# A graph-attention layer on eight cores: front, middle and end of the kernel reordered across the engines

### What is the reference?

```python
def reference(x, adj, W_gcn, W_att, a_att):          # x 4096x128 f32, adj 4096x4096 i32
    h = maximum(layernorm(x), 0.0)
    logx = logmap0(h)                # arccosh(max(h[:,:1],1+1e-7)) * h[:,1:] / |h[:,1:]|
    tmp = concat([0, logx[:, 1:] @ W_gcn])
    h_in = logmap0(proj(expmap0(tmp)))
    h = h_in @ W_att
    e = h @ a_att[:F] + (h @ a_att[F:]).T
    att = softmax(where(adj > 0, e, -9e15), axis=1)
    emb = proj(elu(att @ h))
    out = expmap0(sigmoid(logmap0(emb)))
    return x + out
```

### What was edited?

`high(g+1)` on ScalarE now runs before the squares and the eviction of group g, and `keep_zT(g)` follows the squares of the same group. The first three groups run on VectorE without look-ahead. The first batch's columns get a pause of 16 steps before the lengths are needed, instead of pauses of 6 and 4 later. The squares of groups 6 and 7 go to VectorE, and most of the second batch's columns are taken up only in the masks of groups 2 and 3. TensorE takes the sums for the mean and the first aggregation before the last group's transposes. Groups 3 and 5 (`THIRD`) get their correction from ScalarE, with three products for each of their tiles instead of two. The mean row goes from VectorE to ScalarE and GpSimd. The adjacency is issued group by group as the high halves are made, and the weights come one group later. The scale of 2^8 on z is dropped. The low halves stay on VectorE, as a plain subtraction. In the epilogue ScalarE takes the exponential straight from PSUM with the reciprocal as its scale, the copies `m` and `h` of VectorE go, and GpSimd's second power has 4 elements per partition instead of 8.

```diff
...
-ADJ_AFTER = 4
-WEIGHTS_AFTER = 1
+WEIGHTS_AFTER = 2
+
+
+EDGES = (0, 2, 1, 1, 1, 1, 1, 1)
...
-THIRD = ()
+THIRD = (3, 5)
+
+
+EARLY = 3
+
+
+DVE_SQUARES = (6, 7)
...
-            pool.wait_ge(x_in[ADJ_AFTER], 16)
-            for n in range(GROUPS):
+            pool.memset(th[:, :, 0], COMPLETE).then_inc(th_set, 1)
+
+            def edges(n):
+
                 pool.dma_start(raw[:, group(n), :].rearrange("p t i -> p (t i)"), adj[n]).then_inc(adj_in[n], 16)
 
-            for b in range(2):
+            def split_c(b):
                 pool.wait_ge(c_ready, b + 1)
                 q = batch(b)
                 step(pool.tensor_scalar(cs[:, q], c[:, q], C_SCALE, None, ALU.mult))
                 step(pool.tensor_copy(csplit[:, q, 0], cs[:, q]))
                 pool.tensor_tensor(csplit[:, q, 1], cs[:, q], csplit[:, q, 0], ALU.subtract).then_inc(c_split, 1)
 
+            def mean_terms(turn):
+
+                pool.wait_ge(mW_kept, turn + 1)
+                step(pool.tensor_copy(mWb[:, 0, :], mW[0][:, :]))
+                step(pool.tensor_tensor(mW[1][:, :], mW[0][:, :], mWb[:, 0, :], ALU.subtract))
+                step(pool.tensor_copy(mWb[:, 1, :], mW[1][:, :]))
+                step(pool.tensor_tensor(mW[2][:, :], mW[1][:, :], mWb[:, 1, :], ALU.subtract))
+                pool.tensor_copy(mWb[:, 2, :], mW[2][:, :]).then_inc(mW_ready, 1)
+
             def powers(turn):
-                pool.wait_ge(s1_ready, turn + 1)
-                pool.wait_ge(act_s1_ready, turn + 1)
-                step(pool.tensor_scalar(invl[:, :], s1[:, :], LEAST_SQUARE, None, ALU.max))
-                pool.tensor_tensor(invl[:, :], invl[:, :], power[:, 1, :], ALU.pow).then_inc(invl_ready, 1)
-                pool.wait_ge(y4_ready, turn + 1)
-                pool.tensor_tensor(nn[:, :, :], y4[:, :, :], power[:, :, :], ALU.pow).then_inc(nn_ready, 1)
-
+                pool.wait_ge(Xs_ready, turn + 1)
+                pool.tensor_tensor(invl[:, :], Xs[:, :], power[:, 1, :], ALU.pow).then_inc(invl_ready, 1)
+                pool.wait_ge(s2_ready, turn + 1)
+                pool.tensor_tensor(nn[:, :], s2[:, :], power[:, 0, :], ALU.pow).then_inc(nn_ready, 1)
+
+            n = 0
+            for g in range(GROUPS):
+                if g == GROUPS - 2:
+                    split_c(0)
+                pool.wait_ge(zhi_ready, g + 1)
+                for _ in range(EDGES[g]):
+                    edges(n)
+                    n += 1
+            split_c(1)
+            mean_terms(0)
...
             def high(g):
                 act.wait_ge(z_ready, (g + 1) * GT)
-                act.activation(zhi[:, group(g), :], z[:, group(g), :], ACT.Copy,
-                               scale=Z_SCALE).then_inc(zhi_ready, 1)
+                act.activation(zhi[:, group(g), :], z[:, group(g), :], ACT.Copy).then_inc(zhi_ready, 1)
 
             def keep_zT(g):
                 act.wait_ge(zT_made, g + 1)
@@ -266,12 +296,16 @@
                 act.activation(zT[:, g % 2, :], pZT[g % 2], ACT.Copy).then_inc(zT_ready, 1)
 
             def squares(g):
+                if g in DVE_SQUARES:
+                    return
                 for t in range(g * GT, (g + 1) * GT):
                     last = act.activation(zsq[:, t, 1:F], z[:, t, 1:F], ACT.Square, accum_out=s[:, t:t + 1])
...
             def lengths(b):
-                act.wait_ge(s_ready, PARTS[b + 1])
+                act.wait_ge(s_ready, sum(g not in DVE_SQUARES for g in range(PARTS[b + 1])))
+                if b == 1:
+                    act.wait_ge(dve_s_ready, 1)
...
+            def mean_row(turn):
+                act.wait_ge(mean_made, turn + 1)
+                act.activation(mcol_junk[:, :], pMean, ACT.Copy, accum_out=mcol[:, :]).then_inc(mcol_ready, 1)
+                act.wait_ge(mW_made, turn + 1)
+                act.activation(mW[0][:, :], pMW, ACT.Copy).then_inc(mW_kept, 1)
+
+            high(0)
             for g in range(GROUPS):
-                high(g)
+                if g + 1 < GROUPS:
+                    high(g + 1)
+                if g == SPLIT:
+                    logarithms(0)
+                squares(g)
                 if g == SPLIT + 1:
-                    logarithms(0)
-                if g:
-                    keep_zT(g - 1)
-                if g == SPLIT:
-                    roots(0)
-                squares(g)
-                if g == SPLIT - 1:
-                    lengths(0)
-                if g == 1:
+                    weights_of(0)
+                keep_zT(g)
+                if g == 2:
                     act.wait_ge(w_in, 16)
                     act.activation(wsq_junk[:, :], wg_s[:, 1:1 + PROBES], ACT.Square,
                                    accum_out=wsq[:, :]).then_inc(wsq_ready, 1)
-                if g == SPLIT + 2:
-                    weights_of(0)
-            keep_zT(GROUPS - 1)
+                if g == SPLIT - 1:
+                    lengths(0)
+                    roots(0)
...
-            for g in range(3, GROUPS):
-                corrections(g)
+            corrections(3)
             for b in range(2):
                 act.wait_ge(probed, PARTS[b + 1])
-                act.activation(probe_sq[:, batch(b), :], pProbe[b][:, :, TERMS:COLS], ACT.Square,
-                               scale=1.0 / Z_SCALE).then_inc(probe_squared, 1)
+                act.activation(probe_sq[:, batch(b), :], pProbe[b][:, :, TERMS:COLS], ACT.Square).then_inc(
+                    probe_squared, 1)
+            for g in range(SPLIT, GROUPS):
+                corrections(g)
+                if g == SPLIT:
+                    mean_row(0)
 
             def finish(turn):
                 act.wait_ge(summed, turn + 1)
                 for t in range(OWN):
                     act.activation(aggS[:, t * P:(t + 1) * P], pAgg[:, t * P:(t + 1) * P],
                                    ACT.Copy).then_inc(agg_ready, 1)
-                for half in range(2):
-                    tiles = slice(half * HALF, (half + 1) * HALF)
-                    act.wait_ge(m_ready, 2 * turn + half + 1)
-                    act.activation(m[:, tiles, :], m[:, tiles, :], ACT.Exp).then_inc(ex_ready, 1)
+                for t in range(OWN):
+                    act.wait_ge(rden_ready, 2 * turn + t // HALF + 1)
+                    act.activation(m[:, t, :], pOut[t // HALF][:, t % HALF, :], ACT.Exp,
+                                   scale=rden[:, t:t + 1]).then_inc(ex_ready, 1)
...
             def low(g):
                 dve.wait_ge(zhi_ready, g + 1)
-                dve.scalar_tensor_tensor(zlo[:, group(g), :], z[:, group(g), :], Z_SCALE, zhi[:, group(g), :],
-                                         ALU.mult, ALU.subtract).then_inc(zlo_ready, 1)
+                dve.tensor_tensor(zlo[:, group(g), :], z[:, group(g), :], zhi[:, group(g), :],
+                                  ALU.subtract).then_inc(zlo_ready, 1)
...
+                for _ in range(16 if b == 0 else 0):
+                    yield
...
-                for _ in range(6 if b == 0 else 0):
-                    yield
...
-                for _ in range(4 if b == 0 else 0):
+                for _ in range(2 if b == 0 else 0):
...
+            def mean_of(g):
+                step(dve.tensor_tensor(nmean[:, group(g)], stats[:, group(g), 1], stats[:, group(g), 4], ALU.add))
+                dve.tensor_scalar(nmean[:, group(g)], nmean[:, group(g)], -0.5, None, ALU.mult).then_inc(mean_ready, 1)
+
+
+            for g in range(EARLY):
+                for t in range(g * GT, (g + 1) * GT):
+                    last = statistics(t)
+                step(last)
+                mean_of(g)
+                for _ in centre(g):
+                    pass
+                if g:
+                    low(g - 1)
+            prepare()
+            for t in range(EARLY * GT, (EARLY + 1) * GT):
                 last = statistics(t)
             step.start(last)
-            for g in range(GROUPS):
+            for g in range(EARLY, GROUPS):
                 q, after = group(g), range((g + 1) * GT, min((g + 2) * GT, TILES))
                 if g == SPLIT:
                     between = columns(0)
                 step.end()
                 step.start(dve.tensor_tensor(nmean[:, q], stats[:, q, 1], stats[:, q, 4], ALU.add))
                 next(between, None)
-                if g:
-                    for t in after[:GT // 2]:
-                        statistics(t)
-                        next(between, None)
+                for t in after[:GT // 2]:
+                    statistics(t)
+                    next(between, None)
                 step.end()
                 dve.tensor_scalar(nmean[:, q], nmean[:, q], -0.5, None, ALU.mult).then_inc(mean_ready, 1)
                 next(between, None)
-                if g:
-                    for t in after[GT // 2:]:
-                        last = statistics(t)
-                        next(between, None)
-                    if after:
-                        step.start(last)
```

(214 more changed lines are left out.)

47 lines of the change are left out of this document (16 added, 31 removed).

### Where does the old version spend its time?

How to read it: one execution, slowest core, us unless ns; L and a number is a source line. 1 busy time by engine, 2 the same in 40 slices (tenths; PEclk the granted TensorE clock), 3 DMA queues, 4 the chain that set the end, 5 groups by cost and what they waited for, 6 DMA issues and landing times.

```text
span 82.7 us, 1098 instructions; the slowest of 8 cores (80.1 to 82.7 us)
## 1 busy us (share of the span) xinstructions
PE 38.1 (46%) x290; PEld 21.0 (25%) x290; DVE 56.8 (69%) x280; ACT 31.8 (38%) x115; POOL 10.8 (13%) x27
## 2 busy tenths in 40 slices
PE   0000083634615144226859999956998590000000
PEld 0000082533413133214213454422352180000000
DVE  0491739999659770994699999999936569818250
ACT  4135007799786959179505000000000123394100
POOL 5000099100000330000003000000000000323500
PEclk9999999999999999999999999998589999655555
DMA  1959934999999999999000000000000000000011
GB/s 19 241 145 282 337 117 73 145 121 162 153 151 158 164 162 174 184 180 200 16 0 0 4 0 0 0 8 0 0 0 0 0 0 0 0 8 0 8 65 65
DMA packets 2888, 6.92 MB, mean 84 GB/s; under 512 B 320, under 2 KB 832, under 8 KB 2880
## 3 DMA queue, kind: packets, MB, share of 16 engines
q0 software_dynamic: 1152, 4.19, 32.5%
q1 hardware_dynamic: 1584, 2.49, 10.3%
q10 hardware_dynamic: 144, 0.13, 0.5%
HBM read 10.75 MB, written 0.26 MB: 133 GB/s over the span
## 4 chain that ended last, share of the span: by engine, by line
DVE 43%; PE 16%; ACT 12%; issue 11%; DMA 8%; POOL 3%; SPq 1%; POOLq 1%; DVEq 0%; ACTq 0%
DMA sb_xs<-x 8%; DVE sb_arena L514 7%; ACT sb_zT L266 7%; DVE sb_zlo L521 7%; PE bank L797 6%; DVE sb_z L379 5%; DVE sb_arena L385 4%; PE bank L764 3%; DVE sb_stats L374 3%; POOL sb_nn L241 2%; PE bank L773 1%; ACT sb_arena L270 1%; DVE sb_h L648 1%; POOL sb_invl L239 1%; DVE sb_m L644 1%
## 5 line engine op out<-in xcount | busy, mean ns | idle before, releaser
L764 PE MATMUL bank<-sb_id,sb_arena 128*128 128x128 f16 x64 | 8.2, 310 | 13.9 <-DVE sb_arena L385 13.8
L797 PE MATMUL bank<-sb_arena 128*128 128x512 f16 x32 | 11.8, 468 | 2.5 <-DVE sb_arena L514 2.5
L374 DVE BATCH_NORM_STATS2 sb_stats<-sb_xs 128x6 f32<-128x128 f32 x32 | 7.7, 281 | 5.6 <-DMA sb_xs<-x 5.6
L797 PE MATMUL bank<-sb_arena,sb_zlo 128*128 128x512 f16 x32 | 10.7, 452 | 0.9 <-DVE sb_zlo L521 0.9
L514 DVE TENSOR_SCALAR sb_arena<-sb_raw,sb_whi 128x512 f16<-128x512 bf16 x32 | 10.2, 344 | 0.2
L259 ACT ACTIVATE sb_arena<-sb_z 128x512 f16<-128x512 f32 x8 | 5.0, 628 | 13.5 <-DVE sb_z L379 13.5
L764 PEld LDWEIGHTS bank<-sb_id,sb_arena 128*128 128x128 f16 x64 | 6.4, 143 | 14.6 <-issue 10.4
L270 ACT ACTIVATE sb_arena<-sb_z 128x127 f32<-128x127 f32 x32 | 9.3, 295 | 0.0
L521 DVE SCALAR_TENSOR_TENSOR sb_zlo<-sb_arena,sb_delta 128x128 f16<-128x128 f16 x32 | 9.0, 343 | 0.0
L334 ACT ACTIVATE sb_aggS<-bank 128x128 f32<-128x128 f32 x4 | 0.8, 283 | 21.1 <-PE bank L797 21.1
L773 PE MATMUL bank<-sb_probe,sb_zT 128*128 128x26 bf16 x64 | 3.1, 184 | 12.3 <-ACT sb_zT L266 12.3
(11 more groups left out here) (131 smaller groups left out, 58.5 us busy)
## 6 DMA issues: line engine op xcount, KB each, us to landing
sb_raw<-adj POOLq DMA_DIRECT2D x8, 512.0 KB, 17.9
sb_xs<-x SPq DMA_DIRECT2D x7, 256.0 KB, 7.0
sb_w_all<-weights SPq DMA_DIRECT2D x1, 257.0 KB, 5.5
out<-sb_res SPq DMA_DIRECT2D x2, 128.0 KB, 2.3
sb_xs<-x ACTq DMA_DIRECT2D x1, 128.0 KB, 2.7
sb_xs<-x SPq DMA_DIRECT2D x1, 128.0 KB, 2.5
```

Of the source, the lines that this page charges most:

```text
L374: return dve.bn_stats(stats[:, t, :], xs[:, t, :])
L764: last = pe.transpose(pZT[g % 2][:, n * P:(n + 1) * P], split[:, g * GT + k, half, :], id16[:, :])
L797: return pe.matmul(pAgg[:, :], features, edges, start=start, stop=stop)
```

### How long did it take before?

| | |
|---|---|
| time, median of 3 runs | 83.92 us (82.85 to 84.01) |
| profiled execution | 84.5 us, span of its slowest core 82.7 us |
| spans of the cores | 80.1 to 82.7 us |
| VectorE busy | 56.8 us (69%) |
| TensorE matmul busy | 38.1 us (46%) |
| ScalarE busy | 31.8 us (38%) |
| GpSimd busy | 10.8 us (13%) |
| chain that ended last | VectorE 43%, TensorE 16%, ScalarE 12%, issue 11%, DMA 8% |

### What happened to the run time?

The edit saved 10.7% of the run time.

The changed kernel takes 74.75 us (median of 4 runs, 74.49 to 74.84) against 83.9 us before: ratio 0.893, 95% interval 0.885 to 0.900, 9.2 us less. Some executions fall into a slower state of the chip; the medians of the changed kernels and all ratios are taken without them. The profiled execution's slowest core has a span of 72.9 us, with 72.1 to 72.9 us over the cores.

The account below looks back on a forecast made before the run. No engine was taken as full in the front, VectorE as the limit from 41 to 57 us, then TensorE's backlog. Gains of 4 + 1.3 + 1.4 = 6.7 us took 83.9 to 77.2 us, range 74.8 to 80.5.

Parts of the forecast that it names:

- 4 us ahead of the masks: Front: high halves ahead, the pauses and the later second batch remove most of VectorE's 4.3 us standing; masks begin 4 us earlier.
- 1.3 us in the middle: Middle: correction and mean-row work leaves VectorE, TensorE pays for added products and becomes the limit; only 1.3 us taken.
- 1.4 us in the epilogue: Epilogue: dropped m and h operations and GpSimd's smaller power together counted as 1.4 us of the gain.
- TensorE's product for the maximum: Front, 31 to 41 us: VectorE stands while this product sits behind a group's transposes and probes; no separate size.
- The squares moved to VectorE: Front: eight squares on VectorE give back about 1.7 us of the gain.
- 1.9 us for two groups of corrections: Middle: four correction operations take 0.93 us on VectorE, so two groups off it save 1.9 us.
- 1.5 us for the mean row: Middle: six chained operations of about 0.29 us each leave VectorE, saving some 1.5 us more.
- eight more products: Middle: TensorE pays about 2.1 us for them, judged by 47 products being busy 6.1 us in 8 us.
- TensorE would become the limit: Middle: with VectorE relieved and products added, TensorE sets the pace, so only 1.3 us is taken from this stage.
- The 0.6 us for the dropped copies: Epilogue: m and h operations, 0.6 us a pair, go; PSUM exponentials and combining operations replace them; 0.6 us saved.
- The 0.8 us from the smaller power: Epilogue: GpSimd's power of 4 elements takes 1.04 us against 1.74, and the operation ahead goes: 0.85 us saved.
- The strongest way to the other side: Masks of group 4: late last transposes delay lengths and weights; with late adjacency and half clock, about 85.8 us.

### Why was the prediction right, and where it was not?

The forecast was 77.2 us, range 74.8 to 80.5, as the sum of 4 us ahead of the masks, 1.3 us in the middle and 1.4 us in the epilogue. Measured were 74.75 us, at the lower edge of the range: the direction was right, and the gain of 9.2 us is larger than the 6.7 forecast. By the traces of the slowest cores the three stages gave 3.6, 5.4 and 0.7 us, so two came out smaller than forecast and the middle 4 us larger; that the total still lies at the edge of the range owes something to luck.

**The main cause** is the order of VectorE's own instructions ahead of the masks. Starting from the changed kernel with ScalarE's and TensorE's front orders undone (74.26 us), undoing VectorE's order as well gave 79.82 us, 5.6 us slower. Its first mask then came at 39.1 us, later than the 37.3 us of the kernel before, as that run kept eight squares more on VectorE; the front's net gain is the 3.6 us by which the first mask is earlier in the changed kernel. What was not tried is VectorE's old order together with the new orders of ScalarE and TensorE: whether these would have taken out part of the same waits is open. The second cause is work taken off VectorE in the middle: with the mean row and the corrections of two groups put back the changed kernel took 78.39 us, 3.6 us slower (3.1 by the ratios to the kernel before on the same chip). The epilogue gives 0.7 us by the traces.

**Ahead of the masks, the size was right and the reason half wrong.** The prediction took 4 us from three things: high halves ahead on ScalarE, the pauses, and the later second batch. The first mask came 3.6 us earlier, with eight squares more on VectorE ahead of it. But ScalarE's order alone undone cost 0.3 us (75.04 us), and the second batch taken up at once, with the last group's transposes ahead of the aggregation, cost nothing (74.73 us). The prediction also named TensorE's product for the maximum, which sits behind a group's transposes and probes. So it does in the trace before, where VectorE stood 2.7 us for it, but with TensorE's order put back together with ScalarE's the wait stayed away (74.26 us). What counts is how much other work VectorE has in its queue ahead of the instruction that waits. With the old pauses it came to the maximum ahead of group 7's centring and stood 2.7 us; with the new ones it asks behind that centring and the first square. The first three groups are done one after the other, and the second wait for x (2.3 us before on the slowest core, 0.3 to 1.9 on the others) is gone. Waits of 1.0 us for the root and 0.5 us for the logarithm vanish as well. VectorE's waits ahead of the first mask, the first load's included, add up to 6.4 us with its new order and 12.0 us with the old one, which is the whole 5.6. The pauses, the first groups' order, the probe vector's place and the weights' were undone together, and which of them cures which wait was not tried. The Trainium skill, in "PSUM — Partial Sum Buffer", section "Engine vs sequencer instructions", says that VectorE's queue is strictly first in, first out; the trace agrees, the 2.7 us being idle time of VectorE with the centring of group 7 still to come.

**The squares moved to VectorE** were booked as a loss of 1.7 us. They cost 0.7 us: with them back on ScalarE the kernel took 74.51 us (0.2 us faster by the medians, 0.9 by the ratios), and from VectorE's first operation to the first mask it was 29.3 us instead of 30.0. For the most part they ran in time in which VectorE would have stood between small dependent operations and for the last high half.

**In the middle, the step that failed is a deduction.** The prediction counted 1.9 us for two groups of corrections and 1.5 us for the mean row, 3.4 us in all, and then took 2.1 us off for eight more products, because TensorE would become the limit. The 3.4 us agree with the 3.1 to 3.6 us that undoing both costs. The 2.1 us were not to be charged. They are mis-sized already: 6.1 us for 47 products are 0.13 us each, so 1.05 us for eight, and in the trace eight masked products take 1.7 us. And they cost next to nothing. With all corrections back on VectorE and eight products fewer, the last mask and the last product both came 2.1 us later, 0.4 us of which was there at the first mask, and the last product ended 1.2 us after the last mask, as in the changed kernel. TensorE had stood 1.9 us between the first mask and the last product and now stood 4.1, so the eight products had run in time in which it would have waited for VectorE.

That TensorE becomes the limit was not far off, though. In the changed kernel its products follow each other without a gap from 43 us on, and when VectorE's last mask was brought forward by 2 us (second batch at once, 74.73 us) the last product stayed within 0.4 us of where it was, with TensorE busy all the time behind the last mask. The two engines are nearly in balance: the relief of VectorE by two groups gave its 1.7 us of the stretch, and a further one gave nothing in that run.

In the kernel before, TensorE's backlog from 57 us on had come from waits for masks between checks (three gaps, 1.7 us in all), on four of the eight cores from 3.4 us at half the clock, and from sums kept for the end, and the mean row waited behind it.

**What stays open in the middle:** the traces show 5.4 us there and the two undone parts account for 3.1 to 3.6. Before the change the stretch from the first mask to the last product was 28.4 us on the four cores whose clock dipped and 27.3 us on the four without, and in the changed kernel with the mean row and the two groups' corrections put back it is 26.1 us (median; 25.5 to 26.6 over the cores). So 1.1 us of the difference goes with the clock on the slowest cores, and about 1.2 us is left, perhaps to the sums' and checks' other places, which no run isolated.

**In the epilogue, half of the forecast came.** The 0.6 us for the dropped copies did not: from the last product to the sums of squares it took 5.6 us before and after. The two exponentials from PSUM (0.62 us a pair) and the combining operations (0.61 us a pair) stand one behind the other where the copies had overlapped with ScalarE. The 0.8 us from the smaller power did come, 1.13 us in place of 1.74 and no operation ahead of it: from the last sum to ScalarE's exponentials it is 1.25 us instead of 2.07.

Step by step from the kernel before, which took 84.4 us on the chips of these runs: everything changed but the front's orders, 79.8 us, 4.6 less; VectorE's order as well, 74.3 us, 5.6 less; the new orders of ScalarE and TensorE on top, 74.75 us, 0.5 more (1.0 by the ratios). So these last two didn't help in this kernel.

The strongest way to the other side, that the last group's transposes behind the first aggregation would hold up the masks of group 4, did not occur. VectorE stood 1.9 us for the second batch's lengths, as in the kernel before (1.8 us), and it makes no difference to the time whether they come there or 6 us earlier, because with VectorE earlier TensorE sets the end. The clock didn't dip in the changed kernel before the last product, on any core, and the forecast had no sum for its 85.8 us.

### What carries over to other kernels?

In an in-order queue a cure for a wait on another engine can be to put more of the waiting engine's own work ahead of it: VectorE's own order gave 5.6 us here, while reordering the engines that it waits for gave nothing on top of it. An unbroken row of products on one engine doesn't show by itself what its work costs. Shift work between the engines and see which end moves: eight products fewer on TensorE didn't make up for 1.8 us more of VectorE's work, and VectorE done 2 us earlier left the last product where it was, so both are near the limit in this stage. Before charging an engine for added work, look for its idle time in the stage. "Perfetto Trace Analysis" in the Trainium skill, section "Optimization Strategy", gives the same first step, to find the gaps on the limiting engine and what ended them; here the four largest gaps ahead of the masks, apart from the first load, made 7.4 us in the kernel before (2.7, 2.3, 1.4 and 1.0), of which 1.4 are left, and 1.2 us of new waits for high halves came.

### What did the runs show of the hardware?

GpSimd's power operation took 1.04 to 1.13 us for 4 elements a partition and 1.74 us for 8, so that every element counts in a chain as short as this epilogue's. The granted clock is not the same for cores that do the same work in the same execution. Before the change it stood at its lower level (0.50 of full speed, 1.2 of 2.4 GHz) from 58 to 60 us on core 2 and at 1.00 on cores 3 and 5. Between the first mask and the last product it was lower for 3.4 us on four of the eight cores, and these took 28.4 us from the first mask to the last product where the other four took 27.3. TensorE had been busy 0.89 us of the 2 us from 54 to 56 us on core 2 and 0.65 us on core 5, which kept its clock, but 0.78 us both on core 1, whose clock fell, and on core 7, whose clock stayed, so that this stretch alone doesn't tell them apart.
